# Two value projections moved between the key and query picks, the first transposed scores moved ahead of the last projection, and GpSimd's adds cut in halves

## What was changed

In the long attention's opening, the first two value projections go between the first key pick and the first query pick, and the first transposed scores and their exponential (new steps s and e) go ahead of the eighth value projection; the loop then leaves those out, and the first products with values wait for seven projections instead of eight. In the causal attention, the picks swap their PSUM banks, the first transposed scores go ahead of the last pick, and the first score tile of the loop goes behind the second transposed scores. GpSimd's adds over 128 x 1024 elements are each issued as two over 128 x 512.

```diff
@@ -336,14 +336,17 @@
                     return 0 if n < 5 else 2 * ((2 * n - 8) % 3)
                 return 0 if n < 6 or n % 2 else 2
 
+            def pick_bank(self, i):
+                return 2 + 2 * (i % 2) if self.causal else 4 - 2 * (i % 2)
+
             def scoresT_bank(self, k):
                 return 2 * ((2 * k + 1) % 3) if self.causal else 4
 
         def value_bank(n):
             return 6 + n % 2 if n < 7 else 6
 
-        full = Paired(0, False, "p p v v" + 4 * " t f p v" + " t p v x t p v t")
-        causal = Paired(1, True, "p p t p t p t p p t p x t p")
+        full = Paired(0, False, "p v v p" + 4 * " t f p v" + " t p v x t p s e v t")
+        causal = Paired(1, True, "p p t p t p t p p t p x t s p")
 
         def paired_tensor(pe, b, a, value, finish, project_values=None):
             T = nc.tensor
@@ -359,9 +362,9 @@
                 shift = 2 if keys else 1
                 for j in range(2):
                     at = P * (s0 + j)
-                    T.matmul(bank(4 - 2 * (i % 2) + j), weights[:, at + shift:at + shift + P], PARTS[:, parts, :],
+                    T.matmul(bank(a.pick_bank(i) + j), weights[:, at + shift:at + shift + P], PARTS[:, parts, :],
                              start=True, stop=False)
-                    last = T.matmul(bank(4 - 2 * (i % 2) + j), weights[:, at:at + P], PARTS[:, parts + 1, :],
+                    last = T.matmul(bank(a.pick_bank(i) + j), weights[:, at:at + P], PARTS[:, parts + 1, :],
                                     start=False, stop=True)
                 last.then_inc(m_picked, 1)
 
@@ -418,12 +421,14 @@
                     pe.wait_ge(m_rows, a.stacks(b, s + 1))
                 if a.causal:
                     if k == 0:
-                        pe.wait_ge(m_stacked, a.stacks(b, PAIRS))
+                        pe.wait_ge(m_stacked, a.stacks(b, PAIRS - 1))
                     elif k + 3 < a.units * PAIRS:
                         pe.wait_ge(m_max, a.tiles(b, k + 4))
                     else:
                         pe.wait_ge(m_exp, a.tiles(b, k - 2))
-                elif k >= 1:
+                elif k == 0:
+                    pe.wait_ge(m_stacked, a.stacks(b, PAIRS - 1))
+                else:
                     pe.wait_ge(m_exp, a.tiles(b, k))
                 for c in a.key_chunks[i]:
                     at, w = a.key_column(c), SEQ - a.first(c)
@@ -472,15 +477,20 @@
             for step in a.opening:
                 if step in n:
                     {"v": project_values, "p": pick, "t": tile, "x": turn_maxima}[step](next(n[step]))
+                elif step == "s":
+                    scores_T(0, 0)
             if a.causal:
                 for s in range(PAIRS):
                     ahead = 3 * s + 5
                     odd = s % 2 == 1
-                    scores_T(s, 0)
-                    tile(ahead)
+                    if s:
+                        scores_T(s, 0)
+                        tile(ahead)
                     if s and not odd:
                         value(s - 1, 1)
                     scores_T(s, 1)
+                    if s == 0:
+                        tile(ahead)
                     tile(ahead + 1)
                     if s and not odd:
                         value(s - 1, 2)
@@ -531,7 +542,7 @@
             def stack_rows(i):
                 keys, s0 = i % 2 == 0, 2 * (i // 2)
                 act.wait_ge(m_picked, a.stacks(b, i + 1))
-                k = 4 - 2 * (i % 2)
+                k = a.pick_bank(i)
                 if keys:
                     last = A.activation(KSTACK[:, s0:s0 + 2, :], PSUM[:, k:k + 2, :], ACT.Identity, bias=max_row[:, 0:1])
                 else:
@@ -548,12 +559,7 @@
                 act.wait_ge(m_values, a.groups(b, v + 1))
                 A.activation(OT[:, v, :], bank(6), ACT.Copy).then_inc(m_outs, 1)
 
-            n = {"v": iter(range(8)), "p": iter(range(PAIRS)), "x": iter(range(1))}
-            for step in a.opening:
-                if step in n:
-                    {"v": values, "p": stack_rows, "x": max_rows}[step](next(n[step]))
-            for s in range(PAIRS):
-                for i in range(a.units):
+            def chunk_exp(s, i):
                     k = a.units * s + i
                     act.wait_ge(m_scoresT, a.tiles(b, k + 1))
 
@@ -568,6 +574,17 @@
                             act.wait_ge(m_acc01, b * (PAIRS - 1) + s)
                     probs, at = a.unit_probsT(s, i), a.scoresT_bank(k)
                     A.activation(probs, PSUM[:, at:at + 2, 0:probs.shape[2]], ACT.Exp).then_inc(m_exp, 1)
+
+            n = {"v": iter(range(8)), "p": iter(range(PAIRS)), "x": iter(range(1))}
+            for step in a.opening:
+                if step in n:
+                    {"v": values, "p": stack_rows, "x": max_rows}[step](next(n[step]))
+                elif step == "e":
+                    chunk_exp(0, 0)
+            for s in range(PAIRS):
+                for i in range(a.units):
+                    if s or i or a.causal:
+                        chunk_exp(s, i)
                     if i == 0 and s and not a.causal:
                         copy_out(s - 1)
                     if i == 0 and s >= 3 and s % 2 and a.causal:
@@ -643,11 +660,14 @@
                 if s >= 2:
                     pool.wait_ge(m_sums, b * PAIRS + s - 1)
                 total = acc[s % 2].rearrange("p (e q) -> p e q", e=2)
-                g.tensor_tensor(total, a.probsT(s, 0), a.probsT(s, 1), ALU.add).then_inc(m_acc01, 1)
+                for e in range(2):
+                    last = g.tensor_tensor(total[:, e, :], a.probsT(s, 0)[:, e, :], a.probsT(s, 1)[:, e, :], ALU.add)
+                last.then_inc(m_acc01, 1)
                 for c in (2, 3):
                     pool.wait_ge(m_exp, a.tiles(b, 4 * s + c + 1))
                     pool.drain()
-                    last = g.tensor_tensor(total, total, a.probsT(s, c), ALU.add)
+                    for e in range(2):
+                        last = g.tensor_tensor(total[:, e, :], total[:, e, :], a.probsT(s, c)[:, e, :], ALU.add)
                 last.then_inc(m_acc, 1)
             pool.drain()
 
@@ -1292,6 +1312,8 @@
 
                 def project_values(n):
 
+                    if n == 1:
+                        pe.wait_ge(s_d_qb, 2 * b + 2)
                     if n >= 2:
                         pe.wait_ge(s_d_vs, b * 8 + (n - 1 if n < 7 else n))
                     T.matmul(bank(value_bank(n)), YT[:, (n // 2) * P:(n // 2 + 1) * P],
@@ -1300,8 +1322,8 @@
                              start=False, stop=True).then_inc(s_d_v, 1)
                 def value(s, c):
 
-                    if s == 0 and c == 0:
-                        pe.wait_ge(s_d_vs, b * 8 + 8)
+                    if c == 0 and s in (0, 4):
+                        pe.wait_ge(s_d_vs, b * 8 + (7 if s == 0 else 8))
                     pe.wait_ge(m_exp, full.tiles(b, 4 * s + c + 1))
                     if c == 0 and s:
                         pe.wait_ge(m_outs, full.groups(b, s))
```

## The program it belongs to

```python
# L1 self attention, per sequence; combined projection Wc gives q, k (128 each) and v (1024)
c = leaky_relu(x @ Wc.T + bc, 0.01)
q, k, v = split(c)                               # 16 heads: 8, 8 and 64 wide
attn = softmax(q @ k.T / sqrt(8))                # 512 x 512 for each head
x = x + leaky_relu((attn @ v) @ Wo.T + bo, 0.01)
...
# L1 mixture-of-experts block: attention with 16 heads of 8 under a causal mask
wei = softmax(where(mask, q @ k.T * d ** -0.5, -inf))
attn = wei @ v
```

## Where the time went without the edit

| | before |
|---|---|
| time, median of 3 runs | 1999.37 us (1997.93 to 2007.63) |
| time of the profiled execution | 1998.25 us |
| its span in the profile | 1996.5 us |
| mean granted TensorE clock | 0.932 |
| TensorE busy (matmul) | 1750.7 us, 88% |
| VectorE busy | 1089.8 us, 55% |
| ScalarE busy | 845.1 us, 42% |
| GpSimd busy | 515.1 us, 26% |
| chain that ended last, TensorE's share | 66% |

### Profiler output for the unedited kernel

One profiled execution on the slowest core, in us unless ns is written; L12 is line 12 of the kernel. 1 busy time (PEld: TensorE's weight loads), 2 busy tenths in 40 slices (PEclk: granted clock), 3 DMA queues, 4 the chain that ended last, 5 costly groups with the idle time before them and its releaser, 6 DMA issues.

```text
span 1996.5 us, 27188 instructions
## 1 busy us (share of the span) xinstructions
PE 1750.7 (88%) x10505; PEld 998.9 (50%) x10505; DVE 1089.8 (55%) x2162; ACT 845.1 (42%) x1406; POOL 515.1 (26%) x574
## 2 busy tenths in 40 slices
PE   3599789897888989998989889998988998989888
PEld 2354545553434555574455546634545573455556
DVE  4577467464464655446646464564656446656542
ACT  2222222222453535445635354464536445635442
POOL 2377077230064002101710030054003002700120
PEclk7799899897789998898999989999999899999999
DMA  7000000000000000000000000000000000000000
GB/s 213 0 1 1 1 0 0 0 1 1 0 1 1 1 1 1 1 1 6 1 1 1 1 1 1 1 6 1 1 1 1 1 1 6 1 1 1 1 1 6
DMA packets 18261, 13.27 MB, mean 7 GB/s; under 512 B 7644, under 2 KB 14784, under 8 KB 18144
## 3 DMA queue, kind: packets, MB, share of 16 engines
q1 hardware_dynamic: 17951, 11.65, 2.1%
q10 hardware_dynamic: 192, 0.02, 0.0%
HBM read 10.55 MB, written 1.05 MB: 6 GB/s over the span
## 4 chain that ended last, share of the span: by engine, by line
PE 66%; issue 10%; DVE 7%; POOL 6%; ACT 5%; POOLq 5%; DVEq 1%; DMA 0%; SPq 0%
PE PSUM L1310 6%; PE PSUM L1487 6%; PE PSUM L1497 5%; PE PSUM L432 4%; PE PSUM L1389 4%; PE PSUM L1358 3%; PE PSUM L388 3%; PE PSUM L1374 2%; POOLq L876 2%; POOLq L874 2%; POOL OTA L878 2%; POOL OTA L873 2%; PE PSUM L1456 2%; PE PSUM L410 2%; PE PSUM L1370 2%
## 5 line engine op out<-in xcount | busy, mean ns | idle before, releaser
L588 DVE TENSOR_REDUCE negmax<-PSUM 128x2 f32<-128x1024 f32 (+3 forms) x256 | 255.9, 1015 | 106.0 <-PE PSUM L394 65.7
L234 POOL TENSOR_TENSOR rstd<-var,neg_half 128x4 f32<-128x4 f32 (+1 forms) x33 | 33.5, 1014 | 905.4 <-DVE var L224 819.9
L570 ACT ACTIVATE PTA<-PSUM 128x1024 f32<-128x1024 f32 (+1 forms) x224 | 214.0, 962 | 95.6 <-PE PSUM L432 94.8
L1497 PEld LDWEIGHTS PSUM<-W,PTA 128*128 128x128 f32 x1024 | 133.1, 191 | 57.2 <-issue 54.5
L1827 ACT ACTIVATE PTA<-PSUM,V 128x512 f32<-128x512 f32 x128 | 87.8, 686 | 153.8 <-PE PSUM L1487 153.7
L1310 PE MATMUL PSUM<-PTA,VA 128*64 128x512 f32 x512 | 145.0, 644 | 4.7 <-ACT OTA L549 2.2
L650 POOL TENSOR_TENSOR QXA<-QXA,PTA 128x1024 f32<-128x1024 f32 x56 | 132.8, 2372 | 37.8 <-ACT PTA L570 34.1
L1487 PE MATMUL PSUM<-YT,W 128*128 128x512 f32 x256 | 140.0, 637 | 0.0
L1497 PE MATMUL PSUM<-W,PTA 128*128 128x128 f32 x1024 | 134.5, 275 | 0.0
L432 PE MATMUL PSUM<-QSTACK,KSTACK 64*128 64x512 f32 (+3 forms) x512 | 110.5, 451 | 21.1 <-ACT PTA L570 11.1
L2226 DVE TENSOR_REDUCE nmax<-PSUM 128x1 f32<-128x589 f32 x128 | 97.7, 766 | 35.4 <-PE PSUM L1364 35.4
(11 more groups left out here) (421 smaller groups left out, 3632.6 us busy)
## 6 DMA issues: line engine op xcount, KB each, us to landing
W<-in_L_ffn_W_dram SPq DMA_DIRECT2D x1, 2048.0 KB
out_dram<-X SPq DMA_DIRECT2D x4, 256.0 KB, 2.3
PTA<-in_L_attn_Wc_dram SPq DMA_DIRECT2D x1, 640.0 KB
PTA<-in_L_attn_Wo_dram SPq DMA_DIRECT2D x1, 512.0 KB
Wkv<-in_L_xattn_Wkv_dram SPq DMA_DIRECT2D x1, 512.0 KB
KMA<-in_L_attn_ttt_proj_dram SPq DMA_DIRECT2D x1, 256.0 KB
QXA<-in_L_ffn_w_up_dram SPq DMA_DIRECT2D x1, 256.0 KB
QXA<-in_L_ffn_w_down_dram SPq DMA_DIRECT2D x1, 256.0 KB
```

Source lines behind the costliest of these rows:

```text
L570: A.activation(probs, PSUM[:, at:at + 2, 0:probs.shape[2]], ACT.Exp).then_inc(m_exp, 1)
L588: last = Vv.tensor_reduce(negmax[:, s % 2, t, :], PSUM[:, k:k + 2, at:at + a.width(t)], AX.X, ALU.max, negate=True)
L1497: last = T.matmul(PSUM[:, 2 + e % 2, t * P:(t + 1) * P], HE[:, e % 2, m, t * P:(t + 1) * P], W2[:, e, m, :], start=(m == 0), stop=(m == M ...
```

## Timing with the edit

About level: a run takes 0.36% less time than it did.

The changed kernel took 1993.25 us in the median (1990.60 to 1997.22), the kernel before 1998.58 us in the runs beside it (1991.45 to 2010.30). The ratio is 0.9964, 95% interval 0.9946 to 0.9982: about 7 us faster, a third of a per cent. The profiled execution took 1991.06 us.

The account below looks back on a forecast made before the run. TensorE was taken to bound both attentions. Openings -1 to -5 us, early exponential even (up to +1 us per sequence), halves -4 to -8 and causal order about -2 summed to about -8 us: 1991 us, range 1979 to 2003.

Parts of the forecast that it names:

- The early exponential: Long attention: first transposed exponential starts earlier but delays the last projection's copy and VectorE's next maxima; even, up to +1 us per sequence.
- The wait for the query split: Long openings: two projections fill TensorE's 1.90 us idle; first scores then wait for ScalarE's copy, starting about 0.4 us sooner.
- The first sequence: Long attention's opening in the first sequence: it has no such gap to fill and may lose 1 us.
- The clock: Second sequence's opening, at clock 0.53 for 11 us: if the shorter gap spares it that, 3 to 5 us come back.
- The halves: GpSimd adds colliding with VectorE's small split, in two of four sequences: halving TensorE's 2.19 us wait returns -4 to -8 us.
- The causal attention: Causal attention's new order: may win 0.2 to 1 us in each, about -2 us.
- The way to a slower time: Sequences without collisions: late maxima and shifted phases make new collisions and half clock spells, giving 2006 us; chance of slower 0.12.

## Afterwards

### Why the time came out as predicted, with three steps of the sum wrong

The forecast was 8 us less, 1991 us; the medians differ by 5.3 us and the ratio of 0.9964 stands for 7 us. That the number was met is luck: what the change was to gain and what it gained are different things. The main cause is the place of the two value projections between the key and the query picks. With that alone in the kernel before, the ratio is 0.9968 (0.9936 to 0.9999), and the highest of its runs is 1999.6 us, where the kernel before reaches 2011.6 us. The time from the first key pick to the first product with values, added up over the four long attentions, fell with it from 119.0 us (an execution at 1998 us) and 128.9 us (one at 2010 us) to 111.9 us. The changed kernel without the projections was not run, and the interval of the ratio nearly reaches 1. What the projections take away is less the wait than what follows it. In the kernel before TensorE stands still for 1.90 us ahead of the query picks, and in 12 of 15 openings traced with that order (sequences 2 to 4) it then worked at half clock (0.50, 1.2 GHz) for 3.4 to 13.7 us. Four openings that did so for 10 us or more, in executions of 2010 us, reached the first product with values 33.0 to 33.1 us after the first key pick, two others after 34.6 us, against 28.8 and 29.0 us in the two openings at full clock of another execution. With the projections between the picks, 14 of 18 openings ran at full clock throughout their first 20 us, and the other four lost it for 3.4 us.

The parts do not add up. The early exponential (the first transposed scores and their exponential ahead of the last projection) gives 6 to 8 us of this back: in the changed kernel the time to the first product with values is 118.0 to 119.5 us. With it there are also no more waits of 2.19 us, which TensorE had where VectorE's small split of the maxima ran into a GpSimd add; behind the first product with values the four long attentions take 290 us instead of 295 us. GpSimd's adds in halves end these waits too, and to more effect (287 us); alone they gave more than the whole change, a ratio of 0.9943 (0.9914 to 0.9972). The changed kernel without the early exponential has both gains, 110.9 and 287.3 us, and took 1980.95 us.

The Trainium skill, "TensorE: Matmul & The Clock Gate", section "What's actually happening", says that one and the same kernel makes a different number of products at the low clock from run to run. The runs here agree: the unchanged program takes 1991 to 2012 us, and two of its executions at 2010 us have all three later openings at a granted clock of 0.65 or 0.66 over 15 us, one at 1998 us only one.

Point by point:

- The wait for the query split gives way to one for ScalarE's copy. Right: 1.90 us became 1.11 us. The first scores start 6.20 us after the first key pick instead of 6.99 us, 0.8 us sooner where 0.4 us was said; the two waits that the prediction names, 1.90 and 1.21 us, give 0.7 us by themselves.
- The first sequence, which has no such wait, may lose 1 us. Right in the traces in which it starts at half clock: its first scores come 7.7 us after the first key pick instead of 6.35 us. Where it starts at full clock they come after 6.20 us instead of 5.79 us.
- The clock: 3 to 5 us were to come back, in the second sequence only. The mechanism was right. The size was read from one execution, in which one of three openings was hit; in two others of the same kernel all three were, and each lost 4 to 6 us. Alone the projections gave about 6 us by the ratio, but by an interval of 0.2 to 13 us.
- The early exponential: the first transposed scores and their exponential ahead of the last projection were called even, up to 1 us more in each sequence. The waits were read rightly, 2.13 us became 0.87 and 1.94 us. This step failed on the time: the sum held nothing for the clock behind the waits. Taking the early exponential out of the changed kernel brought the median from 1995.98 to 1980.95 us. It makes VectorE's next maxima wait for the last projection's copy, so the first product with values comes 1.6 us or more later in sequences 2 to 4, and in the four long attentions TensorE is busy 10 us longer with the same products. In all 20 long attentions traced with it TensorE was at half clock for 6.8 us or more from the pair of waits on; with the late exponential and its one wait of 2.13 us that came in 10 of 24, and in 5 more for 3.4 us. That the longer pair of waits brings it about is only argued.
- The halves: where VectorE's two small operations that split the maxima collide with a GpSimd add, TensorE waits 2.19 us; cutting the adds in two was to return 4 to 8 us, half or more of the sum. This step failed. The collision is real and the halves cure it where it happens: alone in the kernel before they gave 1990.05 us against 1999.34 us, and two long attentions with the same opening clock took 99.7 and 103.5 us instead of 104.2 and 106.4 us, 4.5 and 2.9 us less, about the 2 to 4 us said for each collision. But in the changed kernel the collision does not come without the halves either, and the sum counted both parts. In three traced executions with the early exponential and whole adds, none of the 12 long attentions has the wait of 2.19 us; in four with the late exponential and whole adds, 10 of 16 have it. With and without halves the changed kernel measured 1995.98 and 1992.97 us.
- The causal attention: about 2 us less. This step failed as far as is known. Its opening waits fell by 0.4 us in each sequence (1.21 and 0.73 us became 0.32, 0.74 and 0.49 us), but from the first key pick to the end of the last product with values its four stretches took 224.6 us together, after 221.4 and 224.3 us in two executions before. At full clock one such stretch takes 54.3 to 54.5 us with the new order and 54.1 to 54.3 us with the old one. No gain shows. This part was not run alone.
- The way to a slower time, new collisions and half clock from late maxima, came to pass in part: no new collision, but the half clock that goes with the early exponential ate much of what the other parts gave. The forecast was met because two errors nearly cancel. Without the early exponential the projections, the halves and the causal order gave 25 us by the ratio of 0.9875 (0.9833 to 0.9917), where the sum had 7 to 15 us for them; and the early exponential, called even, then took 15 us back.

The collision itself: the split is two operations over 128 x 8 that take 0.17 us each when GpSimd is idle. Begun while GpSimd is in an add, the first ended only 0.03 us after the add did; the next add then began before the second, which took 2.35 us. The Trainium skill, "SBUF — State Buffer", section "Who interferes with whom", says that a VectorE cast in a two-port mode, or a VectorE operation with two inputs in SBUF, shares its second port with GpSimd, and that whichever comes first keeps it for its whole instruction. The traces agree, with 1.23 and 2.35 us for the pair under whole adds and 0.29 and 1.15 us under half adds; that this cast ran in a two-port mode is not shown.

### What to carry to other kernels

When a wait of TensorE is filled with work that was due anyway, look at the clock in the stretch behind it as well as at the wait: here 0.8 us of waiting stood for 4 to 6 us of products at half clock. Profile more than one execution where the runs fall into groups, since one trace shows only one draw. When a change has several parts, take each one out of the whole and also put each in alone: a part that helps alone may be idle in company, and a step that looks even by its waits can cost more than the whole change gains. Look at the stages behind the changed one too: one causal attention took 54.1 to 58.9 us in kernels with the same code for it, at a mean clock of 1.00 to 0.88.

### What the runs showed of the hardware

The same program's long attentions differ by up to 5.7 us in length (101.50 and 107.19 us, neither with the collision, at a mean clock of 0.97 and 0.90). Whether the collision comes goes with the clock too: in the ten long attentions that have the wait of 2.19 us, TensorE had been at half clock for at most 3.4 us between the wait for the first exponential and the collision; in the 18 others with whole adds, six with the late and twelve with the early exponential, for 6.8 us or more. So the early exponential may end the collision by the clock that it loses; its waits and the clock were not told apart. In one collision GpSimd's next add began 0.09 us after the one before it; in a long attention of the same execution without one, 1.13 us after. Cutting an add in two cost 0.18 us (1.27 and 1.28 us for the halves, 2.37 us whole).
